# Cross-attention with split-precision products: the values' product after the first half of the scores

### What does this kernel compute?

```python
q = _heads(hidden_states @ to_q_w)
s = jnp.einsum('bhqd,bhkd->bhqk', q, k) / np.sqrt(32)
p = jax.nn.softmax(s, axis=-1)                # 77 keys
out = _merge(jnp.einsum('bhqk,bhkd->bhqd', p, v))
out = out @ to_out_w + to_out_b + hidden_states
```

### What does the change do?

On TensorE the first half of the scores of unit u+2 moves ahead of the values' product of unit u (`attend`), which now stands between it and the queries of u+3. On VectorE the subtraction for that half (`shift`) moves from behind `attention_lo` to the front of `transpose`. On ScalarE its exponentials move ahead of the conversions of x (`x_hi`). No instruction is added or taken away, and no buffer changes.

```diff
 # ScalarE
             for u in range(UNITS):
                 attention_hi(u)
+                if unit(u + 2):
+                    exponentials(u + 2, 0)
                 for n in x_tiles(u):
                     x_hi(n)
-                if unit(u + 2):
-                    exponentials(u + 2, 0)
...
 # VectorE
                 if u - 6 >= 0:
                     output(u - 6, u - 6, out_bank(u - 6))
+                if unit(u + 2):
+                    shift(u + 2, 0)
                 if unit(u + 1):
                     transpose(u + 1, 0)
                 if u == UNITS - 1:
                     output(LATE - 1, LATE - 1, out_bank(LATE - 1))
                 if unit(u):
                     attention_lo(u)
-                if unit(u + 2):
-                    shift(u + 2, 0)
                 if unit(u + 1):
                     transpose(u + 1, 1)
...
 # TensorE
             for u in range(UNITS - 1):
-                attend(u)
                 if unit(u + 2):
                     scores(u + 2, 0)
+                attend(u)
                 if unit(u + 3):
                     queries(u + 3)
```

### What does the profiler show before the change?

The page is one execution under the profiler, slowest core; times in us unless marked ns, Lnnn a source line. Parts: engine busy times, 40 slices in busy tenths (PEclk is TensorE's granted clock), DMA queues, the critical chain, the costliest instruction groups (busy, mean ns, idle before and its releaser), DMA issues.

```text
span 488.8 us, 13788 instructions
## 1 busy us (share of the span) xinstructions
PE 482.5 (99%) x6033; PEld 410.3 (84%) x6033; DVE 373.5 (76%) x575; ACT 159.5 (33%) x263; POOL 163.3 (33%) x147
## 2 busy tenths in 40 slices
PE   8999999999899999999999999999999999999997
PEld 8999998888788888878888888888888888888886
DVE  4875355888888888788887888878888788888823
ACT  6854123343532333323333233332333332222200
POOL 2072013543733334333343433434434341121200
PEclk9999999999899999999999999999999999999999
DMA  8999212235432433332433244322342323111152
GB/s 287 352 313 375 68 53 81 68 84 165 150 93 92 125 106 101 93 90 95 139 99 93 75 126 128 94 77 91 112 140 78 93 70 110 62 44 44 61 179 107
DMA packets 46341, 58.84 MB, mean 120 GB/s; under 512 B 16458, under 2 KB 26666, under 8 KB 46250
## 3 DMA queue, kind: packets, MB, share of 16 engines
q1 hardware_dynamic: 46282, 57.97, 38.4%
HBM read 42.72 MB, written 16.86 MB: 122 GB/s over the span
## 4 chain that ended last, share of the span: by engine, by line
PE 94%; DVE 2%; DMA 2%; ACT 1%; POOL 0%; SPq 0%; issue 0%; ACTq 0%
PE psum L661 55%; PE psum L691 15%; PE psum L710 11%; PE psum L649 7%; PE psum L606 6%; DMA work<-wk 1%; DVE arena L498 1%; DMA xstage<-xT 1%; DVE work L523 0%; DVE smax L521 0%; DVE ssum L529 0%; ACT work L429 0%; POOL arena L379 0%; SPq L223 0%; ACT arena L445 0%
## 5 line engine op out<-in xcount | busy, mean ns | idle before, releaser
L661 PE MATMUL psum<-arena 128*128 128x512 f32 (+1 forms) x1215 | 288.1, 390 | 0.0
L661 PEld LDWEIGHTS psum<-arena 128*128 128x128 f32 x1215 | 223.8, 189 | 43.2 <-issue 0.4
L373 POOL TENSOR_TENSOR work<-work,ssum 128x616 f32<-128x616 f32 x80 | 97.6, 1220 | 241.8 <-DVE ssum L531 241.8
L429 ACT ACTIVATE work<-work 128x616 f32<-128x616 f32 x80 | 57.7, 721 | 173.3 <-DVE work L523 173.3
L529 DVE TENSOR_REDUCE ssum<-work 128x8 f32<-128x616 f32 x80 | 63.6, 795 | 36.4 <-ACT work L429 35.0
L691 PE MATMUL psum<-arena 128*128 128x308 f32 x480 | 84.9, 312 | 2.2 <-DVE work L523 2.1
L691 PEld LDWEIGHTS psum<-arena 128*128 128x128 f32 x480 | 72.2, 188 | 13.2 <-issue 9.7
L540 DVE STREAM_TRANSPOSE work<-work 128x640 f32<-128x640 f32 x80 | 67.0, 838 | 17.7 <-PE psum L710 17.7
L498 DVE TENSOR_TENSOR arena<-psum,arena 128x512 fp32r<-128x512 f32 (+1 forms) x90 | 57.8, 648 | 24.3 <-ACT arena L433 16.5
L521 DVE TENSOR_REDUCE smax<-psum 128x8 f32<-128x616 f32 x80 | 62.9, 786 | 8.4 <-PE psum L691 8.4
L523 DVE TENSOR_TENSOR work<-psum,smax 128x616 f32<-128x616 f32 x80 | 64.0, 800 | 2.8
(11 more groups left out here) (22 smaller groups left out, 110.9 us busy)
## 6 DMA issues: line engine op xcount, KB each, us to landing
xstage<-xT SPq DMA_DIRECT2D x37, 256.0 KB, 3.9
io<-xT SPq DMA_DIRECT2D x35, 256.0 KB, 3.9
outT<-io SPq DMA_DIRECT2D x35, 256.0 KB, 2.9
arena<-v_scratch SPq DMA_DIRECT2D x96, 40.0 KB
k_scratch<-arena SPq DMA_DIRECT2D x4, 770.0 KB, 7.4
arena<-k_scratch SPq DMA_DIRECT2D x140, 19.2 KB, 2.1
work<-wk SPq DMA_DIRECT2D x8, 320.0 KB, 4.7
work<-wv SPq DMA_DIRECT2D x8, 320.0 KB, 5.3
```

The source lines that it names most:

```text
L373: nc.gpsimd.tensor_tensor(p, p, rows8(ssum, i).unsqueeze(3).broadcast_to([P, TT, 2, KEYS]), ALU.mult).then_inc(norm_done, 1)
L429: nc.scalar.activation(p, p, ACT.Exp, scale=SCALE).then_inc(exp_done, 1)
L661: last = nc.tensor.matmul(psum[:, bank, cols], w[:, a, k, m * P:(m + 1) * P], moving[:, c, k, cols], start=(k == 0 and i == 0), stop=(k == ...
```

### How long did it take before?

| | before |
|---|---|
| median of 3 runs | 490.53 us (490.50 to 491.83) |
| profiled execution | 490.54 us, span 488.8 us |
| TensorE matmul busy | 482.5 us (99%), 6033 instructions |
| TensorE weight load busy | 410.3 us (84%) |
| VectorE busy | 373.5 us (76%) |
| ScalarE busy | 159.5 us (33%) |
| GpSimd busy | 163.3 us (33%) |
| granted TensorE clock, mean | 0.997 of full speed |
| chain that ended last | PE 94%, DVE 2%, DMA 2%, ACT 1% |

### What happened to the run time?

Change in run time: +1.2%.

The changed kernel takes 495.65 us (median of 6 runs, 494.51 to 500.5) where the kernel before takes 490.51 us (6 runs): ratio 1.0122, 95% interval 1.0079 to 1.0165. It is 1.2% slower, and the time lies above the range that was given.

The account below looks back on a forecast made before the run. The prediction took the kernel to be bound by TensorE, busy 99% of the span. It summed 490.5 + 1.4 + 1.95 - 0.5 = 493.35, said as 493.3 us, range 491.0 to 495.2.

Parts of the forecast that it names:

- both places: Waits the values' product had filled: at the output weights' conversion, +1.4 us, and in the second unit, 1.95 us together.
- the 1.4 us of the product behind each wait: TensorE, second unit and output weights' conversion: scores wait first, the values' product runs behind them, +1.4 us each.
- 0.8 us for a later subtraction: Second unit: VectorE's shift slips because ScalarE's x conversions stand behind the exponentials; half is given back, +0.8 us.
- the first place: Second unit, scores wanted at 87.3 with the product behind them: 1.4 + 0.8 - 0.25 = 1.95 us slower.
- the steady stage: Some 35 units with almost no change expected, as new neighbours cost near what the old ones take: -0.5 us in all.
- the forecast's strongest way to a faster time: Entering the 32x32 product after short 308-column products saves 0.1 us in each of 38 units, about 490.0 us; faster 0.06.
- 0.25 back for a wait that goes: Second unit: one TensorE wait of 0.25 us on VectorE's shift disappears, -0.25 us.
- the second place: Output weights' conversion: the shift comes no earlier, so scores wait first and the product comes behind, +1.4 us.

### Why was the prediction wrong?

The forecast was 493.3 us, 2.85 us above the kernel before, in a range of 491.0 to 495.2; the kernel took 495.65, 5.1 us above it. The direction was right and both places were named; the size was little over half of what came.

**The main cause.** On TensorE, which is busy 98% of the span, the values' product had been filling a part of two waits for VectorE's subtraction of the row maximum; the change puts the scores, which need that subtraction, in front of the product. TensorE's waits there grow from 2.1 to 6.2 us. The new order in iterations 0 and 1 alone took 492.76 us and in iterations 4 and 5 alone 493.47 us, beside 490.39 and 489.82 us of the kernel before; with the old order in iterations 0 to 5 and the new one in all the others the kernel took 490.53 beside 489.82. The 32 later iterations together carry 0.7 us. The three parts add up to 6.7 us and not to 5.1, so they don't simply add: with iterations 4 and 5 alone the clock stayed low longer behind the same wait of 3.96 us (0.62 for 8.67 us; in the changed kernel 0.54 for 3.71 us and then full).

**The step that failed: what a wait costs, priced without the clock.** The forecast added the 1.4 us of the product behind each wait and 0.8 us for a later subtraction, all at full clock; it had no term for TensorE's clock. After the waits TensorE also ran slower: behind the two waits of the changed kernel the granted clock was 0.54, where 1.0 is 2.4 GHz and 0.5 is 1.2, and scores and product took 1.65 and 2.05 us instead of 0.94 and 1.41 in the first place. With the two waits filled by matmuls whose result nobody reads the mean clock was 1.0 in all five runs and the kernel took 493.56 beside 490.39 us: 3.2 us above the kernel before where the changed kernel is 5.1. The six executions of the changed kernel go the same way: 494.51 us at a mean clock of 0.997, four of 495.59 to 497.78 us at 0.993, 500.5 us at 0.986. In the traces the clock cost 1.33 us in the first place and 1.20 in the second, while in the kernel before it cost 0.64 net: together 1.9 of the 2.6 us by which the sum was short of the traces (2.3 by the medians). The sign was in the trace before, in a row that the forecast passed over. The queries behind the wait of 1.84 us took 5.19 us, where the same 15 products take 3.6 to 3.7 elsewhere:

```profile
127.63 5.19 PE L661 MATMUL psum<-arena 128*128 128x512 f32 x15
```

The Trainium skill says in "TensorE: Matmul & The Clock Gate", Part 1, that the slow state is the default and that activity releases it, and, of the start of a kernel, that the number of slow matmuls varies from run to run. The filled waits agree with the first. A like variation shows here behind a wait: 2.21 us were followed by a clock of 0.54 in one kernel's profiled execution and by 1.00 in another's.

**The step with the wrong sign: the steady stage.** The forecast took 0.5 us off for some 35 iterations. From iteration 6 to the last product the trace shows 336.08 us instead of 335.60, 0.48 more, and with the new order there alone the kernel was 0.7 us slower (ratio 1.0012, 1.0003 to 1.0022). Nothing is gained when the product comes behind the short products of the scores: an iteration is 10.16 us in either order, 0.01 us more with the new one over 30 of them. Six products of 308 columns take 0.93 us to the start of the values' product and 0.85 to full-array products in the changed kernel, and 15 of 512 columns took 3.53 and 3.43 us in the kernel before: the entry costs about 0.1 us behind either shape. So does the restart behind the product: 0.94 instead of 0.84 us for the scores there before, 3.54 instead of 3.43 for the queries now. That refutes the forecast's strongest way to a faster time, 0.1 us an iteration by a cheaper entry. This step is 1.0 us of the 2.6.

**Right in sum, with parts that offset: the first place.** The forecast had 1.95 us for iteration 1: 1.4 for the product behind the wait, 0.8 for the later subtraction, 0.25 back for a wait that goes. With the new order in iterations 0 and 1 alone and the clock at 1.0 the stretch was 1.92 us longer. The mechanism is the forecast's, but the closeness is partly luck: the scores started 0.52 us later (16.99 us instead of 16.47 behind the last scores ahead of the loop), not 0.8, scores and product up to the queries took 1.49 us more (2.42 instead of 0.93), and only 0.09 came back (the queries took 3.54 us to the next start instead of 3.63). In the changed kernel ScalarE's conversion of x ends its wait for the load 1.5 us later, counted from those last scores ahead of the loop (13.45 instead of 11.92 us), where the forecast had 1.6, and the copy of the queries and the subtraction come behind it:

```profile
87.77 0.63 ACT L445 ACTIVATE arena<-xstage 128x512 fp32r<-128x512 f32 x1 [3.66 <-DMA xstage<-xT]
88.31 0.58 ACT L433 ACTIVATE arena<-psum 128x512 fp32r<-128x512 f32 x1
88.93 0.69 DVE L498 TENSOR_TENSOR arena<-psum,arena 128x512 fp32r<-128x512 f32 x1 [3.91 <-ACT arena L433]
...
90.36 0.80 DVE L523 TENSOR_TENSOR work<-psum,smax 128x616 f32<-128x616 f32 x1
```

**Right in sum, wrong in its parts: the second place.** The forecast had 1.4 us for iteration 5 and said that the subtraction comes no earlier. At full clock on both sides the stretch is 1.32 us longer (15.28 with the waits filled, 13.96 with the old order up to iteration 5). But the subtraction came 0.7 us later: in iteration 4 the new order brings the exponentials and the normalisation forward, so GpSimd starts its conversions of the output weights 0.4 us before VectorE's instead of 0.4 us after, and VectorE's takes 1.82 us instead of 1.12. That was offset by a wait of 0.75 us that the old order has at full clock ahead of the second half of the scores, and the new one doesn't, so this agreement is luck. VectorE's conversion took 1.82 or 1.83 us in all four traces with the new order in iteration 4, where GpSimd's started first, and 1.12 or 1.13 us in the four with the old one. By the Trainium skill ("SBUF — State Buffer", "Who interferes with whom") a VectorE instruction with two SBUF inputs contends with a GpSimd instruction that reads SBUF, and issue order decides which of them waits. These times agree with it. No run here took GpSimd's conversions away, so that GpSimd lengthens VectorE's conversion is argued from the order of the starts.

The parts of the miss: clock +1.89, steady stage +0.98, and three small differences together -0.24 (-0.09 in iteration 1, -0.07 in iterations 2 to 4, -0.08 in iteration 5), in sum the 2.63 us between 2.85 forecast and 5.48 in the loop of the two traces. What stays open is when the clock falls: after waits of 1.84 to 2.21 us the profiled executions show both, and each kernel has one such trace. Open is also what the new order on ScalarE or VectorE alone would cost, since every run changed the order on all three engines together.

### What carries over to other kernels?

Before an independent piece of work moves on the engine that sets the time, look for the waits that it stands in. Here the steady stage had slack and lost 0.7 us in 32 iterations; most of the loss sat in a few odd iterations, with the first loads and a one-time conversion. Price a wait on TensorE by its length and by the clock behind it, and look in the trace of before for matmul groups that are long for their shape, since they show where that has happened already. When an order changes, ask also which operations on VectorE and GpSimd now start in the opposite order.

### What did the runs show of the hardware?

- The same idle time does not always bring the same clock: after 1.84 us the granted clock fell (0.66 over the next 5.03 us), after 1.85 us it stayed at 1.00 in one kernel and fell to 0.66 over 5.05 us in another; after 2.21 us it was 0.54 once and 1.00 once. Behind the four longer waits (2.56, 3.26, 3.96 and 3.96 us) it fell each time.
- The slow stretch varies too: behind a wait of 3.96 us 1.20 us were lost in the changed kernel, while behind a shorter one of 3.26 us the clock was at 0.50 for 3.9 us and at 0.74 for 4.6 more. With the new order in iterations 4 and 5 alone it was 0.62 over 8.67 us behind the same 3.96 us.
- Matmuls whose result nobody reads make the kernel faster here, 495.65 to 493.56 us by the medians (5.1 and 3.2 us above the kernel before), with the first scores behind the second wait starting at the same time (4.97 and 4.96 us after the scores ahead of the wait).
- VectorE's subtraction of two 128x640 operands in SBUF took 0.77 us where it started 0.35 us ahead of GpSimd's own with GpSimd idle before, 1.12 us where it started while GpSimd's normalisation still ran (0.45 us left) and 0.4 us ahead of GpSimd's own, and 1.82 us where GpSimd's own had started 0.4 us ahead.
